# One cast of ScalarE moved ahead of another, and one early load of x cut in two, in a split-precision MLP kernel

**Profile.** How to read it: one execution, slowest core, us unless ns; L and a number is a source line. 1 busy time by engine, 2 the same in 40 slices (tenths; PEclk the granted TensorE clock), 3 DMA queues, 4 the chain that set the end, 5 groups by cost and what they waited for, 6 DMA issues and landing times.

```text
span 227.3 us, 2906 instructions
## 1 busy us (share of the span) xinstructions
PE 221.3 (97%) x988; PEld 178.0 (78%) x988; DVE 195.9 (86%) x267; ACT 154.9 (68%) x243; POOL 32.4 (14%) x44
## 2 busy tenths in 40 slices
PE   8999999999999999999999999999999999999991
PEld 3778788888788888888868888888888888888771
DVE  4689998896978999999898999989896999986773
ACT  5899976959949859892886546546455768743540
POOL 0000002011020020000012222243426202000014
PEclk9999999999999999999999999999999999999996
DMA  6999989989999999747539886675899898600000
GB/s 223 402 376 416 363 293 370 327 282 290 328 344 240 335 305 293 255 165 235 188 91 274 243 294 208 229 236 168 264 300 358 195 319 193 195 0 1 3 0 1
DMA packets 19294, 54.56 MB, mean 240 GB/s; under 512 B 2836, under 2 KB 3220, under 8 KB 19280
## 3 DMA queue, kind: packets, MB, share of 16 engines
q1 hardware_dynamic: 16448, 49.65, 61.3%
q0 software_dynamic: 2688, 4.47, 12.6%
q10 hardware_dynamic: 144, 0.26, 0.4%
HBM read 53.58 MB, written 0.01 MB: 236 GB/s over the span
## 4 chain that ended last, share of the span: by engine, by line
PE 97%; POOL 1%; issue 0%; DVE 0%; POOLq 0%; DVEq 0%
PE acc L1050 92%; PE acc L1178 2%; PE acc L1213 2%; POOL inv L496 0%; PE acc L1191 0%; PE acc L1207 0%; POOLq L159 0%; POOL inv L501 0%; PE acc L1199 0%; DVE var_inverse L854 0%; DVE var L883 0%; DVE cancelled L859 0%; DVE y L909 0%; DVE zeros L939 0%; DVEq L908 0%
## 5 line engine op out<-in xcount | busy, mean ns | idle before, releaser
L717 DVE TENSOR_TENSOR xe_lo<-xe_raw,xe_hi 128x1024 fp32r<-128x1024 f32 (+1 forms) x46 | 53.2, 1174 | 11.7 <-ACT xe_hi L603 11.4
L1050 PE MATMUL acc<-xe_lo,we_hi 128*128 128x512 f32 x160 | 62.5, 391 | 0.1
L1050 PE MATMUL acc<-xe_hi,we_lo 128*128 128x512 f32 x160 | 62.3, 389 | 0.0
L603 ACT CAST xe_hi<-xe_raw 128x1024 fp32r<-128x1024 f32 (+1 forms) x46 | 46.1, 1009 | 23.6 <-PE acc L1050 21.2
L1050 PE MATMUL acc<-xe_hi,we_hi 128*128 128x512 f32 x160 | 43.9, 390 | 0.0
L603 ACT CAST xt_hi<-x_sum 128x2048 fp32r<-128x2048 f32 x15 | 28.7, 1911 | 11.2 <-DVE x_sum L788 11.2
L717 DVE TENSOR_TENSOR xt_lo<-x_sum,xt_hi 128x2048 fp32r<-128x2048 f32 x15 | 34.3, 2287 | 1.9 <-ACT xt_hi L603 1.9
L1050 PEld LDWEIGHTS acc<-xe_lo,we_hi 128*128 128x128 f32 x160 | 30.0, 188 | 7.2 <-issue 1.1
L1050 PEld LDWEIGHTS acc<-xe_hi,we_hi 128*128 128x128 f32 x160 | 30.0, 188 | 6.8 <-issue 0.6
L1050 PEld LDWEIGHTS acc<-xe_hi,we_lo 128*128 128x128 f32 x160 | 30.0, 188 | 6.1
L1050 PE MATMUL acc<-xt_lo,ws_hi 128*128 128x512 f32 x68 | 26.5, 390 | 0.1
(11 more groups left out here) (114 smaller groups left out, 296.3 us busy)
## 6 DMA issues: line engine op xcount, KB each, us to landing
xe_raw<-x SPq DMA_DIRECT2D x49, 512.0 KB, 5.2
xs_raw<-x SPq DMA_DIRECT2D x15, 768.0 KB, 6.1
stage<-w SPq DMA_DIRECT2D x22, 256.0 KB, 5.4
x_sum<-x SPq DMA_DIRECT2D x7, 512.0 KB, 5.2
x_sum<-x POOLq DMA_DIRECT2D x7, 512.0 KB, 7.4
x_sum<-x SPq DMA_DIRECT2D x8, 256.0 KB, 4.4
stage<-w SPq DMA_DIRECT2D x2, 128.0 KB, 3.0
xe_raw<-x ACTq DMA_DIRECT2D x1, 256.0 KB, 3.0
```

The source lines that it names most:

```text
L603: act.copy(hi_of(u, part), raw_of(u, part)).then_inc(hi_ready[part.buffer], 1)
L717: dve.tensor_tensor(lo_of(u, part), raw_of(u, part), hi_of(u, part).bitcast(F32), ALU.subtract)\
L1050: return pe.matmul(acc[:, bank, :], w, x, start=first, stop=True, skip_group_check=True)
```

**Starting point.**

| | before |
|---|---|
| kernel time, median of 3 (lowest to highest) | 228.69 us (228.54 to 228.69) |
| profiled execution: time, span | 229.06 us, 227.3 us |
| TensorE matmul busy, granted clock | 221.3 us (97%), 0.992 |
| VectorE, ScalarE, GpSimd busy | 195.9 us (86%), 154.9 us (68%), 32.4 us (14%) |
| TensorE's share of the chain that ended last | 97% |
| DMA, stretch 0 to 36 us | 12.56 MB, mean 349 GB/s |
| hi cast of the four sums of a seven (128x2048), mean | 1.91 us |
| hi cast of a half of an eight (128x1024) | 1.04 us |
| lo of a half of an eight, of the four sums, mean | 1.22 us, 2.29 us |

**Computes.**

```python
x = x.reshape(-1, 2 * F)                    # 1024 rows, F = 5120
x1, x2 = (x[:, :F], x[:, F:])
h1 = leaky_relu(layer_norm(x1 @ W1.T))      # W1: 256 x 5120
h2 = leaky_relu(layer_norm(x2 @ W1.T))
h1 = leaky_relu(layer_norm(h1 @ W2.T))      # W2: 64 x 256
h2 = leaky_relu(layer_norm(h2 @ W2.T))
h = jnp.concatenate([h1, h2], axis=-1)
h = leaky_relu(layer_norm(h @ W3.T))        # W3: 8 x 128
return h @ W4.T                             # W4: 1 x 8
```

**Change tried.** In the first run of eights (`i == 0`), ScalarE's order for the fourth pair (`u`, the last eight before the first seven `n`) was: hi of its first half, weights of `n`, hi of the sums of `n`, hi of the fourth pair's second half. After it, hi of the second half stands ahead of hi of the sums. VectorE's and TensorE's order is the same. The load of x for the first pair's second half (128x1024, 512 KB) becomes two of 256 KB with a semaphore for the first; the first of the two hi casts that read it waits for the first piece alone.

```diff
+        second_x_landed = sem("second_x_landed")
...
-            load_half(1)
+            second_half = x_half_of(0, pair, 1)
+            sp.dma_start(xe_raw[:, 1, 0:NC], second_half[:, 0:NC]).then_inc(second_x_landed, 16)
+            sp.dma_start(xe_raw[:, 1, NC:], second_half[:, NC:]).then_inc(xe_landed[1], 16)
             load_w(1)
             load_half(2)
...
                     if part is UNITS[0].parts[0]:
                         act.wait_ge(first_x_landed, 16)
+                    elif part is UNITS[0].parts[2]:
+                        act.wait_ge(second_x_landed, 16)
                     else:
                         act.wait_ge(xe_landed[s], landed)
...
                         hi(u, u.parts[0])
                         if j == 1:
                             end_w(n)
+                            if i == 0:
+
+                                hi(u, u.parts[1])
                             hi(n, n.parts[1])
-                        hi(u, u.parts[1])
+                        if i:
+                            hi(u, u.parts[1])
```

**After the run.** Change in run time: -0.24%.

| | before | after |
|---|---|---|
| kernel time, median (lowest to highest), 22 runs each | 228.90 us (228.53 to 229.84) | 228.61 us (228.20 to 229.18) |
| ratio after to before, 95% interval | | 0.9976 (0.9965 to 0.9988) |
| profiled execution: time, span | 229.06 us, 227.3 us | 228.32 us, 226.5 us |
| VectorE, ScalarE busy | 195.9 us, 154.9 us | 196.0 us, 155.2 us |
| DMA packets | 19294 | 19438 |

The kernel became faster by 0.24%. Of 228.90 us that is 0.55 us; applied to the 228.69 us of the first three runs, the ratio gives 228.14 us.

What follows compares the result with a forecast made beforehand. The prediction took TensorE to bound the kernel. Three waits, 0.15 + 0.30 + 0.31 = 0.76 us, less 0.1 us for remainders, gave 228.69 - 0.66 = 228.03 us, range 227.7 to 228.6.

Steps and rivals of the forecast that it cites:

- TensorE bounds the kernel, and a wait taken away before 26 us reaches the end: From 26.17 us TensorE runs 398 matmuls in 90.73 us unbroken; earlier savings reach the end unless a helper engine or load falls behind.
- The wait of 0.31 us at the fourth pair's second half goes: TensorE's next matmul, due at 25.86 us, came at 26.17; with the moved cast VectorE's lo should end near 25.67 us.
- ScalarE's later work can stand the delay, of about 0.5 us: ScalarE's cast of the sums comes about 0.5 us later, but TensorE wants it only near 30 us.
- The split load moves ScalarE's chain up by 0.45 us: At the first pair's second half, the first piece lands about 0.6 us sooner; ScalarE's chain gains about 0.45 us.
- the waits of 0.15 and 0.30 us: TensorE's waits at 8.57 us (first pair's second half, 0.15 us) and 12.18 us (second pair, 0.30 us), removed by the split load.
- if loads held ScalarE where it was: Case in which loads keep ScalarE from moving up: only the moved cast pays, up to 0.37 us.
- 0.1 us was taken off for remainders: Deduction from the summed 0.76 us of TensorE's three waits, leaving a gain of 0.66 us.

**Why the prediction was right in its sum and wrong in one of its parts.**

The main cause of the gain is the moved cast. With the load left in one piece and only the cast moved, the kernel took 0.9977 (0.9957 to 0.9996) and, measured again on another chip, 0.9980 (0.9965 to 0.9995) of the time before; with only the load split it took 0.9997 (0.9985 to 1.0009). The whole change took 0.9976 (0.9965 to 0.9988), and 0.9982 and 0.9995 in two later comparisons. So the split load adds nothing that can be told from zero.

The traces say the same of the moved cast. VectorE's lo of the fourth pair's second half, which TensorE waited for, started 11.58 and 11.59 us behind ScalarE's cast of the third pair's first half in the two traces with the cast in its old place, and 11.13 to 11.15 us in the six traces with it moved, with the load whole or split: 0.45 us less. The execution's whole time, counted from that cast, was 215.84 and 215.87 us in the first two and 215.41 to 215.59 us in the six, 0.25 to 0.46 us less.

**TensorE bounds the kernel, and a wait taken away before 26 us reaches the end.** Right. The second layer of the first group started 0.70 us sooner in the trace of after (116.21 against 116.91 us), and nothing was given back behind it. In all eight traces, of every kernel, the time was 112.1 to 112.2 us longer than that start: what sets two executions apart happened ahead of it.

**The wait of 0.31 us at the fourth pair's second half goes, because VectorE no longer waits for ScalarE's cast of the sums.** Right in mechanism, somewhat short in size. VectorE's idle time of 0.36 us there fell to none, and in the kernels with only the cast moved 458 matmuls ran without a break over that place. The sum (0.31 us) left out the restart: behind a wait the second matmul starts 0.31 us after the first (26.17 and 26.48 us before) instead of 0.23, so the wait cost 0.39 us in the traces. The timed kernels with only the cast moved gained 0.23% and 0.20% of 228.8 and 228.9 us, 0.53 and 0.46 us, with wide intervals that hold 0.39.

**ScalarE's later work can stand the delay, of about 0.5 us.** Right that it can, wrong in the size: the moved cast had to wait 0.68 us until TensorE was done with its buffer, and the cast of the sums came 1.26 us later than before. It ended at 25.08 us, VectorE took it at 26.00 us, TensorE wanted it at 29.43 us.

**The split load moves ScalarE's chain up by 0.45 us and takes away the waits of 0.15 and 0.30 us.** This is the step that failed. The sum gave it 0.45 us, more than half of the 0.76 us that it added up; the timed kernels gave it 0.03% with an interval of 0.15% faster to 0.09% slower when made alone, and nothing on top of the moved cast. The prediction took all that ScalarE gains as gained by TensorE, and gave the loads behind it no term, only a sentence: if loads held ScalarE where it was, the moved cast alone would pay, up to 0.37 us. Of all its cases that is the nearest to what came. The runs show three things in its place.

- The room ahead of ScalarE was small. With only the load split, ScalarE was 0.69 us ahead at its next cast of x (9.05 against 9.74 us), and then stood at the load of the third pair's x, which landed at about 12.9 us in this kernel and in the kernel before alike: the cast there started at 12.90 us against 13.22. What was left, 0.32 us, reached the end of this one execution (228.77 against 229.06 us). By the same distance of 215.85 us, an execution of the kernel before with its median time of 228.8 to 228.9 us would have that cast at 12.95 to 13.05 us (an estimate), 0.1 to 0.2 us behind the landing, and little is left to win. No trace of a median execution was taken, so this stays an estimate.
- Where the wait at the fourth pair is gone, the next supplier is close behind. With the load split, ScalarE waited 0.27 us (the load alone split) and 0.23 us (the whole change) for the third pair's x in two traces, and TensorE, in two traces of the whole change, waited again for VectorE at the second and fourth pairs.
- The waits that it was to take away differ from one execution to the next. In three traces of kernels with one load ScalarE could start on that half at 6.72, 7.08 and 7.73 us; the forecast took the middle one as fixed. In the good execution the moved cast alone had its second layer at 116.19 us, as early as the whole change at its best.

How much each of the three takes, and whether smaller pieces have a cost of their own, the runs don't settle: with the pieces kept, the cast moved and ScalarE's first cast waiting for both pieces, the kernel took 0.9997 (0.9988 to 1.0007), longer than expected from the moved cast that it has, while its mean was 0.24 us under that of the kernel before.

**The total.** Forecast was 228.03 us from 228.69, or 0.29% less; measured was 0.24% less. That the sum came out near the mark is in part luck: the moved cast was put too low by its restart (0.31 us for 0.39), the split load too high by its 0.45 us, 0.1 us was taken off for remainders, and the gain scatters from one comparison to the next. The same kernel came out 0.18% and 0.05% under the kernel before in the two later comparisons, both under the 0.2% that was forecast. One trace of each kernel shows too much: the first two differ by 0.74 us in their executions' times (229.06 and 228.32 us), more than the 0.55 us of the ratio, since the trace of before was of an execution later than its median, and that of after of one earlier.

**What to carry to other kernels.**

When several waits lie in a row on the bounding engine, find the chain that supplies them, and look how much room it has before it meets its own next supplier: here ScalarE could move up 0.69 us at one cast and 0.32 us two casts of x later, because the next load landed when it did. Work taken out of the way on that chain was worth the same 0.45 us to VectorE in all six traces that had it, whenever the loads had landed. A wait for a load near the start of the kernel is a draw from a spread; look at it in several traces before it is put in a sum at its value from one. Reordering two casts of ScalarE added no traffic and was worth more here than splitting a load.

**What the runs showed of the hardware that was not expected.**

The landing of the same 512 KB load moved by 1.0 us between three executions (ScalarE's cast behind it started at 6.72, 7.08 and 7.73 us), while the issue stood at 2.11 us in each.

TensorE's first matmuls of x did not run at one pace. The warm-up's start 0.43 us apart, later ones 0.23 us. In the first trace of after, the matmul at 5.83 us was followed by the next at 6.26 us, at the warm-up's distance, and then by 6.50 us; in the trace before, those steps were 0.30 and 0.24 us. With the split load alone a matmul at 5.66 us was followed by the next at 6.09 us. The granted clock stands at 1.00 in all stretches from 0 to 20 us of both traces, so the profile's clock row doesn't show the difference. Three traces of the changed kernel reached the second block at 6.96, 6.64 and 6.69 us; over all eight traces it was 6.58 to 6.96 us. The Trainium skill, "TensorE: Matmul & The Clock Gate", section "Wait — 56ns, not 53.3ns?", gives a distance of 426.7 ns for matmuls of 512 columns at 1.2 GHz and N/2.4 GHz + 2.5 ns, or 215.7 ns, at 2.4 GHz; the first agrees with the warm-up's 0.43 us, the second is below the 0.227 us at which the matmuls of this kernel follow each other.
